# Two pairs' attention in the prologue, and indirect DMAs issued without waits for TensorE

**Profiler page.** How to read it: one execution, slowest core, us unless ns; L and a number is a source line. 1 busy time by engine, 2 the same in 40 slices (tenths; PEclk the granted TensorE clock), 3 DMA queues, 4 the chain that set the end, 5 groups by cost and what they waited for, 6 DMA issues and landing times.

```text
span 862.5 us, 13852 instructions
## 1 busy us (share of the span) xinstructions
PE 623.7 (72%) x3844; PEld 511.2 (59%) x3844; DVE 427.7 (50%) x1093; ACT 336.1 (39%) x657; POOL 520.1 (60%) x540
## 2 busy tenths in 40 slices
PE   5375665879897999798878988896978873766200
PEld 3164344648865886587568757864877763765200
DVE  3533614554565556565845674576567520433111
ACT  1122111435533554355445445454545431544111
POOL 1042076027404777777777777777777777777474
PEclk9676767889996989699969997998898776877555
DMA  1496031244315442654364446346433443443211
GB/s 47 100 276 258 21 102 57 61 113 133 104 43 150 125 107 56 164 149 108 64 172 132 102 102 170 101 98 142 137 97 78 120 132 97 111 95 81 46 38 30
DMA packets 168868, 93.17 MB, mean 108 GB/s; under 512 B 99681, under 2 KB 152929, under 8 KB 168801
## 3 DMA queue, kind: packets, MB, share of 16 engines
q1 hardware_dynamic: 151632, 66.71, 29.5%
q0 software_dynamic: 16384, 25.20, 11.3%
q10 hardware_dynamic: 784, 0.39, 0.2%
HBM read 45.06 MB, written 47.19 MB: 107 GB/s over the span
## 4 chain that ended last, share of the span: by engine, by line
PE 42%; POOL 20%; DVE 13%; issue 12%; DMA 8%; ACT 4%; SPq 1%; POOLq 0%; ACTq 0%; DVEq 0%
POOL sums L435 11%; POOL rows_scratch L421 8%; PE wide_ps L927 8%; PE h_ps L1066 6%; PE y_ps L1081 4%; DMA hx<-xi_scratch 4%; PE wide_ps L947 3%; PE wide_ps L1015 3%; PE turn_ps L1052 3%; PE hidT_ps L1074 2%; PE wide_ps L933 2%; PE side_ps L987 2%; PE side_ps L1006 2%; PE wide_ps L1038 1%; DMA xi_scratch<-xi 1%
## 5 line engine op out<-in xcount | busy, mean ns | idle before, releaser
L421 POOL DMA_INDIRECT rows_scratch<-z_parts,place x256 | 249.6, 975 | 195.3 <-DVE place L854 116.1
L435 POOL DMA_INDIRECT sums<-y_scratch,place x256 | 252.0, 984 | 86.8 <-issue 77.4
L1066 PE MATMUL h_ps<-w_hi,rowsT 128*128 x384 | 120.2, 339 | 54.3 <-issue 32.3
L867 DVE SCALAR_TENSOR_TENSOR twice<-tanh,h_ps 128x512 f32<-128x512 f32 x96 | 65.8, 685 | 136.6 <-ACT tanh L529 136.4
L1081 PEld LDWEIGHTS y_ps<-w_sb,hidT 128*128 128x128 f32 x768 | 106.9, 212 | 38.4 <-issue 37.8
L1081 PE MATMUL y_ps<-w_sb,hidT 128*128 x768 | 112.1, 295 | 20.5 <-ACT hidT L535 20.3
L1066 PEld LDWEIGHTS h_ps<-w_hi,rowsT 128*128 128x128 f32 x384 | 82.7, 215 | 66.6 <-issue 66.0
L1066 PE MATMUL h_ps<-w_lo,rowsT 128*128 x384 | 110.8, 312 | 0.0
L521 ACT ACTIVATE rowsT<-turn_ps 128x512 fp32r<-128x512 f32 x96 | 57.4, 598 | 128.2 <-PE turn_ps L1052 128.1
L529 ACT ACTIVATE tanh<-h_ps 128x512 f32<-128x512 f32 x96 | 57.4, 598 | 103.7 <-PE h_ps L1066 103.6
L1052 PE MATMUL turn_ps<-ident,rows 128*128 128x128 f32 x384 | 69.3, 311 | 24.2 <-DMA rows<-rows_scratch 24.2
(11 more groups left out here) (171 smaller groups left out, 864.4 us busy)
## 6 DMA issues: line engine op xcount, KB each, us to landing
rows<-rows_scratch SPq DMA_DIRECT2D x96, 256.0 KB
y_scratch<-y SPq DMA_DIRECT2D x96, 128.0 KB
rows_scratch<-tanh SPq DMA_DIRECT2D x3, 3072.0 KB, 18.8
xi_scratch<-xi SPq DMA_DIRECT2D x16, 256.0 KB, 2.9
hx<-xi_scratch SPq DMA_DIRECT2D x16, 256.0 KB, 4.5
rows_scratch<-z_parts,place POOLq DMA_INDIRECT x256
sums<-y_scratch,place POOLq DMA_INDIRECT x256
out<-sums SPq DMA_DIRECT2D x64, 64.0 KB
```

The lines of the kernel that those rows point to most:

```text
L421: gp.indirect_dma_start(rows_dram[n], bass.IndirectOffsetOnAxis(ap=place[m % RING][:, r, j:j + 1], axis=0), z_parts[m % 2][:, j // 2, j % ...
L435: gp.indirect_dma_start(y_of[r][:, j // 2, j % 2, :], None, y_dram[m % 3], bass.IndirectOffsetOnAxis(ap=place[m % RING][:, r, j:j + 1], ax ...
L867: ve.scalar_tensor_tensor(twice[:, :, :], tanh[:, :, :], 1.0, halves[:, :, 0, :], ALU.add, ALU.mult).then_inc(S["twice_done"], 1)
L1066: mm = te.matmul(h_ps[:, j * 256:(j + 1) * 256], rowsT[g % 2][:, j * P:(j + 1) * P], w[:, bass.ds(e, 1), :, :].rearrange("d a n h -> d (a ...
```

**Timings so far.**

| | before |
|---|---|
| median of 3 runs | 862.42 us |
| the profiled execution's own time | 864.43 us |
| its span | 862.5 us |
| mean granted TensorE clock | 0.819 |
| TensorE busy | 623.7 us (72%) |
| GpSimd busy | 520.1 us (60%) |
| VectorE busy | 427.7 us (50%) |
| ScalarE busy | 336.1 us (39%) |
| indirect DMAs, scatter and gather | 256 and 256, 975 and 984 ns busy each |
| GpSimd's idle time before a scatter's DMA, before a gather's | 195.3 us, 86.8 us |
| share of the chain that ended last: TensorE, GpSimd | 42%, 20% |

**Task.**

```python
def tower(x):                                   # x: 16 images of 128 x 512
    h = patches(x) @ W.T + b + pos              # 16 x 1024 tokens x 64 channels
    h = h + attention(layernorm(h))
    return h + experts(layernorm(h))

def attention(x):                               # x read as (64 channels, 1024): a reshape, no transpose
    xi = x.reshape(n, c, N)
    K, Q, V = Wk @ xi + bk, Wq @ xi + bq, Wv @ xi + bv
    K, Q = softmax(K, over=tokens), softmax(Q, over=a head's 8 channels)
    return (Wr @ (context(K, V) applied to Q) + br + xi).transpose()

def experts(x):                                 # the two best of 16, gates normalised
    hidden = silu(x @ w1[e]) * (x @ w2[e])      # 64 -> 128
    return sum(gate[e] * (hidden @ w3[e]) for e in top2(x @ gate_w + gate_b))
```

**Patch.** Pairs 0 and 1 start together: pair 1's input, embedding and base have buffers of their own (laid over buffers of the groups, which are not in use yet), and its PSUM results go to `h_ps` and `hidT_ps`, the banks of the groups. The even count of 12 steps gives way to a table. Groups begin at step 22 instead of 24. The experts' load is issued one step earlier, the clearing of the rows' scratch two steps later. GpSimd no longer waits at each step for TensorE's turn of rows, only for the data and buffers that its DMAs use. Pair 6 (`APART`) has its own destination for gathered rows, partial sums and results, so pair 7's gather does not wait for pair 6's sums. A quarter's result is stored two steps after its sum.

```diff
-STEPS = 12
+BEGUN = (0, 6, 12, 24, 37, 50, 64, 78)
+AHEAD = 4
-LAG, SCATTER = 24, 16
+LAG, SPREAD = 22, 6
+SCATTER = (16, 22, 28, 42, 54, 66, 80, 94)
+GATHER = (36, 48, 60, 72, 86, 100, 108, 120)
+SUMS = [[42 + 14 * m + q for q in range(4)] for m in range(5)] + [[113, 114, 115, 116], [119, 119, 120, 120], [121, 122, 123, 124]]
+STORED = 2
-def gather_from(m):
-    return (46, 40, 39)[max(0, m - (PAIRS - 3))]
-def sum_steps(m):
-    return [gather_from(m) + n for n in (3, 4, 6, 7)]
-SPAN = STEPS * (PAIRS - 1) + sum_steps(PAIRS - 1)[-1] + 1
+APART = PAIRS - 2
+SPAN = SUMS[-1][-1] + STORED + 1
+def step_of(m, k):
+    return BEGUN[m] + k - (AHEAD if m == 1 and k <= BASES else 0)
+def second(m):
+    return int(m == 1)
+def used(m):
+    return (0, 0, 1)[m] if m < 3 else m
+def apart(m):
+    return int(m == APART)
+def summed_there(m):
+    return -1 if apart(m) else m - 2 if m == PAIRS - 1 else m - 1
...
+        x_in = (x_in0[:, :, :], twice_y[:, :].rearrange("p (r f) -> p r f", r=2))
+        x_cols = (x_cols0[:, :, :], rows_all[:, 0:2].rearrange("p n j a e -> p (n j a e)").rearrange("p (j c) -> p j c", c=P))
+        base = (base0[:, :, :, :], hidT_all[:, :, :].rearrange("p n (t b e) -> p (n t) b e", b=2, e=E))
+        hx = (hx0[:, :], hid_all[:, :, :, :].rearrange("p n j h -> p (n j h)"))
...
+        y_of = [[rows_of(sums[:, r, :]), rows_of(place)] for r, place in enumerate((hx0[:, :], kexp[:, :]))]
+        part = [rows_of(sums[:, 2, :]), rows_of(xi[:, :, :, :].rearrange("p b t e -> p (b t e)"))]
+        result = [rows_of(sums[:, 3, :]), base0[:, :, :, :]]
...
+        wides, sides = (wide_ps, h_ps), (side_ps, hidT_ps)
...
         # SyncE
+            load_x(1)
...
-                    if k == KEYS and m == 0:
+                    if k == BASES and m == 0:
                         load_experts()
+                    if k == KEYS + 2 and m == 0:
+                        load_x(2)
                         for n in range(3):
                             clear_rows(n)
-                for m, q in sums_at(s):
+                for m, q in sums_at(s - STORED):
                     store_result(m, q)
...
         # GpSimd, gather
-                if j % (COLS // QUARTERS) == 0 and m > 0:
-                    wait(pool, "part_ready", QUARTERS * (m - 1) + q + 1)
-                    wait(pool, "gated_ready", QUARTERS * (m - 1) + q + 1)
+                before = summed_there(m)
+                if j % (COLS // QUARTERS) == 0 and before >= 0:
+                    wait(pool, "part_ready", QUARTERS * before + q + 1)
+                    wait(pool, "gated_ready", QUARTERS * before + q + 1)
+                if j == 0 and apart(m):
+                    wait(pool, "att_ps_ready", 3 * PAIRS)
...
         # GpSimd, the loop over steps
             for s in range(SPAN):
-                if 0 <= s - LAG < GROUPS_ALL:
-                    wait(pool, "rowsT_ps_ready", s - LAG + 1)
-                for m, j in columns_at(s, lambda m: SCATTER):
+                for m, j in columns_at(s, SCATTER):
                     scatter(m, j)
-                for m, j in columns_at(s, gather_from):
+                for m, j in columns_at(s, GATHER):
                     gather(m, j)
...
         # the first group on TensorE, VectorE and ScalarE waits for pair 1, whose buffers it takes
                 if g == 0:
                     pe.wait_ge(S["experts_ready"], 4)
+                    pe.wait_ge(S["zT_ready"], 2)
...
+                if g == 0:
+                    pe.wait_ge(S["owner_ready"], 2)
...
+                if g == 0:
+                    act.wait_ge(S["h2_ready"], 3 * 2)
```

More of the change, by code:

```diff
@@ L118, in vit_kernel @@
         w3_sb = sb("w3_sb", [P, EXPERTS, E])
-        x_in = sb("x_in", [P, 2, FRAMES])
-        x_cols = sb("x_cols", [P, PATCH, P])
+        x_in0 = sb("x_in0", [P, 2, FRAMES])
+        x_cols0 = sb("x_cols0", [P, PATCH, P])
         squares = sb("squares", [P, 2 * BLOCKS * E])
@@ L130, in vit_kernel @@
         xi = sb("xi", [P, 2, BLOCKS, E])
-        base = sb("base", [P, BLOCKS, 2, E])
-        hx = sb("hx", [P, TOKENS])
+        base0 = sb("base0", [P, BLOCKS, 2, E])
+        hx0 = sb("hx0", [P, TOKENS])
         kmax = sb("kmax", [P, 1])
@@ L183, in vit_kernel, with rows_of @@
         place = [sb(f"place{n}", [P, 2, COLS], U32) for n in range(RING)]
-        rows = [sb(f"rows{n}", [P, GROUP, 2, E]) for n in range(3)]
+        rows_all = sb("rows_all", [P, 3, GROUP, 2, E])
+        rows = [rows_all[:, n] for n in range(3)]
         rowsT = [sb(f"rowsT{n}", [P, GROUP * P], F32R) for n in range(2)]
         tanh = sb("tanh", [P, GROUP, HIDDEN])
[L189 to L192, removed]
+        twice_y = sb("twice_y", [P, 2 * GROUP * HIDDEN])
+        twice = twice_y[:, 0:GROUP * HIDDEN].rearrange("p (j h) -> p j h", h=HIDDEN)
+        y = [twice_y[:, GROUP * (HIDDEN + n * E):GROUP * (HIDDEN + (n + 1) * E)].rearrange("p (j e) -> p j e", e=E) for n in range(2)]
+        hid_all = sb("hid_all", [P, 2, GROUP, HIDDEN])
+        hid = [hid_all[:, n] for n in range(2)]
+        hidT_all = sb("hidT_all", [P, 2, GROUP * P])
+        hidT = [hidT_all[:, n] for n in range(2)]
+        x_in = (x_in0[:, :, :], twice_y[:, :].rearrange("p (r f) -> p r f", r=2))
+        x_cols = (x_cols0[:, :, :], rows_all[:, 0:2].rearrange("p n j a e -> p (n j a e)").rearrange("p (j c) -> p j c", c=P))
+        base = (base0[:, :, :, :], hidT_all[:, :, :].rearrange("p n (t b e) -> p (n t) b e", b=2, e=E))
+        hx = (hx0[:, :], hid_all[:, :, :, :].rearrange("p n j h -> p (n j h)"))
         sums = sb("sums", [P, 4, TOKENS])
         w12_in = sums[:, :, :].rearrange("p a (e n h) -> p (a e) n h", n=2, h=HIDDEN)
-        y_of = [sums[:, r, :].rearrange("p (t b e) -> p t b e", b=2, e=E) for r in range(2)]
-        part = sums[:, 2, :].rearrange("p (t b e) -> p t b e", b=2, e=E)
-        result = sums[:, 3, :].rearrange("p (t b e) -> p t b e", b=2, e=E)
+        def rows_of(place):
+            return place.rearrange("p (t b e) -> p t b e", b=2, e=E)
+        y_of = [[rows_of(sums[:, r, :]), rows_of(place)] for r, place in enumerate((hx0[:, :], kexp[:, :]))]
+        part = [rows_of(sums[:, 2, :]), rows_of(xi[:, :, :, :].rearrange("p b t e -> p (b t e)"))]
+        result = [rows_of(sums[:, 3, :]), base0[:, :, :, :]]
         zeros = tanh
@@ L218, in vit_kernel @@
             rowsT_ps_ready rowsT_ready h_done tanh_done twice_done hid_done hidT_ps_ready hidT_ready y_done y_ready
-            part_ready gated_ready result_ready result_out""".split()
+            part_ready gated_ready result_ready""".split()
         S = {n: sem(n) for n in names}
-        x_loaded = sem("x_loaded")
+        x_loaded = [sem(f"x_loaded{n}") for n in range(2)]
+        result_out = [sem(f"result_out{n}") for n in range(2)]
         scattered = [sem(f"scattered{n}") for n in range(3)]
@@ L224, in vit_kernel @@
         y_stored = [sem(f"y_stored{n}") for n in range(2)]
-        gathered = [sem(f"gathered{n}") for n in range(QUARTERS)]
+        gathered = [[sem(f"gathered{n}_{q}") for q in range(QUARTERS)] for n in range(2)]
         rows_zeroed = [sem(f"rows_zeroed{n}") for n in range(3)]
@@ L235, in steps_at @@
             for m in range(PAIRS):
-                k = s - STEPS * m
-                if 0 <= k <= LAST_STEP:
-                    yield m, k
+                for k in range(LAST_STEP + 1):
+                    if step_of(m, k) == s:
+                        yield m, k
         def sums_at(s):
@@ L243, in sums_at @@
                 for q in range(QUARTERS):
-                    if s == STEPS * m + sum_steps(m)[q]:
+                    if s == SUMS[m][q]:
                         yield m, q
@@ L254, in wait_on, with gathers, part_of @@
                 eng.wait_ge(signal, count)
-        def part_of(n):
+        def gathers(m):
+            return 1 if apart(m) else m if m > APART else m + 1
+        def part_of(m, n):
             t0, t1 = ATT[n]
-            src = (wide_ps[:, 0:512], wide_ps[:, 512:1024], side_ps[:, :])[n]
+            wide, side = wides[second(m)], sides[second(m)]
+            src = (wide[:, 0:512], wide[:, 512:1024], side[:, :])[n]
             return slice(t0, t1), src[:, 0:(t1 - t0) * 2 * MIXW].rearrange("p (t b e) -> p t b e", b=2, e=MIXW)
@@ L325, in _ @@
             small(tok_in[:, :], tok_w, "tok_in_done")
-            sp.dma_start(x_in[0:E, 0, :], x_half(0, 0, 0)).then_inc(x_loaded, 16)
-            sp.dma_start(x_in[0:E, 1, :], x_half(0, 0, 1)).then_inc(x_loaded, 16)
+            for par in range(2):
+                sp.dma_start(x_in[0][0:E, par, :], x_half(0, 0, par)).then_inc(x_loaded[0], 16)
             small(pos_in[:, :, :], pos[0].rearrange("(t s) e -> s t e", s=P), "pos_loaded")
             small(emb_bias[:, :], tok_b.partition_broadcast(P), "pos_loaded")
+            load_x(1)
             for d in range(2):
@@ L350, in _ @@
                         load_hx(m)
-                    if k == KEYS and m + 1 < PAIRS:
-                        load_x(m + 1)
```

(64 more changed lines are left out.)

47 lines of the change are left out of this document (24 added, 23 removed).

**Estimate beforehand.** GpSimd's indirect DMAs and TensorE's groups set the time together, with TensorE again last after the change. 166 us to group 0, 482 for 72 groups and 130 for 24 give 778; 51 of tail makes 829, predicted 830, range 808 to 851.

**After the run.** Faster: a run takes 1.2% less time than it did.

The changed kernel takes 852.36 us (median of 10 runs, 849.66 to 857.25), against 863.11 us for the kernel before in the same session (10 runs). The ratio is 0.9882 with a 95% interval of 0.9861 to 0.9904: about 11 us faster, where 32 had been forecast.

The account below looks back on a forecast made before the run.

Parts of the forecast that it names:

- the later prologue: Start of the kernel: interleaving puts off the first scatter by 14 us, to about 122, and group 0 by 12, to about 166.
- the end: Last output rows of the changed kernel: TensorE is again last, at 778 us, with GpSimd's gather 6 through at about 757.
- the tail: Behind the last output rows: 32 issues and the sums, not touched by the change, 51 us.
- 72 groups beside attention at 6.7 us are 482: TensorE's groups that run beside attention, after group 0 at 166 us: 72 of them at 6.7 us each, 482 us.
- 24 without it: TensorE's groups without attention: 24 of them at an estimated 5.4 us each, 130 us.
- paced by TensorE: GpSimd in the kernel before: it stands about 110 us, and the change takes away the stops paced by TensorE.
- The rate: GpSimd's indirect DMA issues in the kernel before: 39.4 us for 32, so 1.23 us each, some 635 us for 512.
- pair 6's gather: GpSimd in the changed kernel: 122 plus 480 issues (595) is 717; with some 40 us of waits, through at about 757.
- bound near its end by the last scatter: End of the kernel before: GpSimd's, late by its earlier stops; ScalarE waits until 804.23 us for pair 6's gather.
- The rival: Prologue 35 us longer, unpaced DMAs keep groups at 6.85 us: about 898, half of each 865; slower by over 0.3%: 0.04.

**Why the prediction was wrong.**

The prediction said 830 us within 808 to 851; the change gave 852.4. It had the direction, the later prologue, the end and the tail right, and missed by one term.

- **The main cause of the measured outcome.** The moved sums cost 27 us and ate most of the gain. Near the end the changed kernel no longer waits for the last pair's rows: the interval before group 84 takes 4.6 us instead of 18.3, the 11 intervals after it 55.7 instead of 66.4 to the last tanh, and the tail 58.4 instead of 63.2, together 29 us. Against this stand 13.7 us of later prologue, and the moved sums. With one pair's attention less beside them, groups 0 to 83 should have become about 20 us shorter (12 groups of the kernel before took about 82.4 us beside attention, the last 12 of the changed kernel, without it, 60.4) and became 6.6 us longer. The reason is that the change's table of steps puts the sums of pairs 0 to 3 beside the query steps of a later pair's attention, where ScalarE's weighing (1.4 us a quarter) and VectorE's sum (1.3 us) stand in a chain that both engines carry: the intervals there took 5.9, 7.0 and 8.4 us instead of 4.9, 5.5 and 6.4. With only those sums put back to their old places the changed kernel took 824.9 us instead of 852.4, and groups 0 to 83 took 535.5 us, 23 less than before. Moved the same way in the kernel before, they gave its intervals the same lengths and cost it 6.6 us.
- **The step that failed.** The forecast added up 166 us to the first group, 72 groups beside attention, 24 without it, and 51 us of tail. What failed is "72 groups beside attention at 6.7 us are 482": they took 7.04 us each, 507 us (from the first tanh at 169.7 to that of group 72 at 676.3). With the sums back in place it was 6.65 us each, 479 us. The diff showed the new places of the sums; the prediction doesn't name them. It took the attention's cost per pair as fixed wherever its neighbours stand, and so gave a saving for the moved pair and no price for what moved beside the others. The other terms of that sum were off by 2 us or less, so the forecast of 830 is near what the change does without its moved sums (824.9).
- **The prologue.** Forecast: first scatter at 122 us, group 0 at 166. Measured: 119.8 and 167.6. The chain of waits shows pair 1's keys, turns and queries in it between pair 0's last steps. Pair 1's attention beside pair 0's put the first scatter off by 12.2 us; the rest of it was hidden.
- **The groups without attention, and the tail.** Forecast 130 us for 24 groups and 51 us of tail. Measured 128 us from group 72's start (about 674) to the last output rows at 802.4, and 51.3 us behind them. The reason behind the first number was in part another than the one given: ScalarE had stood 6.24 and 6.61 us for gathered rows of pairs 5 and 6 within the last groups, and the changed kernel does those sums later. The same table of steps that cost time beside the queries took these two waits away.
- **What GpSimd's freedom was worth.** The prediction put the time that GpSimd stands down to its earlier stops and took the stops "paced by TensorE" for a cost, which the change takes away. That was wrong as a reason: with only that wait taken out of the kernel before, the time was 862.8 us against 863.0, and put back into the changed kernel it gave 850.8 against 852.4. GpSimd's long idle time ended with the places of pairs 0 to 2. The rate was short as well: from the first scatter's issue at 107.56 us to the transfer of the last at 146.93 are 31 steps and not 32, so 1.27 us each and not 1.23, and pair 6's gather was through at 795 us where 757 had been forecast. Neither set the time, since TensorE was last at 802.4 us. That the kernel before was bound near its end by the last scatter was right in part: with 16 indirect DMAs fewer (about 20 us of issues) it took 9.7 us less, and then pair 7's places, ready at 674.2 us, were the limit. What removed this wait in the change is, by the trace, the distance: pair 7's scatter now begins 12 steps ahead of that pair's first group (group 84) instead of 8. It ran from 674.9 to 715.0 us, and group 84 was due only about 735. No run changed the distance alone.
- **The rival.** The strongest way to the slower side was a prologue longer by 35 us and transfers slowed by unpaced DMAs, so that groups keep 6.85 us. The groups did become slow, but not for that reason: they have the same lengths with the pacing and without it.

Open: why step 4 of the attention (the keys, ahead of which TensorE waits for the transposed tokens) got 9.7 us shorter over four pairs with the sums put back beside it, while the three steps ahead of it got 5.1 us longer, and how much the wider spacing alone costs. Beside pairs 6 and 7, with 14 steps between them, the first group took 12.0 us with the sums put back too, and 6.3 to 6.5 us in the kernel before; no run changed the spacing by itself. What pair 6's buffers of its own gave wasn't tried alone either.

**What to carry to other kernels.**

When several tasks share engines that work in order, price each by where its instructions stand, not by its busy time: in the kernel before, a quarter's 1.4 us of ScalarE and 1.3 us of VectorE cost about 0.4 us around a step that waits for a transfer, and 1.0 to 2.0 us a step in the middle of a chain that both engines carry. When a schedule's table is rewritten, list for each entry its neighbour before and after; a side task that moved by a few steps can eat the gain of the main move (here 27 us of 38). Before a wait is removed as a cost, look what ended the idle time in the trace: here it ended with data in all the long cases.

**What the runs showed of the hardware.**

- GpSimd's indirect DMAs of 128 rows kept one pace in all eight traces, with the wait for TensorE and without it. Most have 0.94 to 1.0 us of busy time (a few up to 2.0) and 0.30 us of "issue" that no wait explains. From start to start the median is 1.25 us in a gather and 1.26 in a scatter in each trace, so that 512 of them are a floor of about 640 us for this kernel. In the version of 825 us GpSimd issues from 118 to 813 us, and its gaps of more than 0.6 us add up to only 42 us of that.
- The last groups, without attention, run at 4.7 to 5.5 us each with TensorE busy for 15.5 of 20 us at a granted clock of 0.83. In the kernel before, the stretch from 760 to 820 us showed 0.66, with TensorE busy for 30.5 of 60 us. So a stall there may cost twice, by its length and by slower matmuls behind it; no run separated the two.
